# Left operands of experts 1 to 3: gathered rows transposed in phase 1, sums made on the transposes, operands loaded whole in phase 2

## The chip, the core and the metric

The kernel runs on one core of one Trainium2 chip. The metric is device time in microseconds of one execution. Engines are named as in the profile: PE (TensorE) multiplies, PEld loads its weights, DVE (VectorE), ACT (ScalarE) and POOL (GpSimd) do elementwise work, SP (SyncE) starts most of the DMAs, and POOL starts the indirect ones.

## The reference, cut to what matters

A token mixing layer is followed by a mixture of four experts. This case is about the experts:

```python
logits = flat_x @ Wg + bg                 # flat_x: layer-normed rows, 4096 x 1024
for i in range(E):                        # E = 4
    sel_p, sel_idx = top_k(score_i, 1024) # the 1024 tokens of expert i
    tok = flat_x[sel_idx]                 # 1024 x 1024
    h = gelu(tok @ W1[i])                 # W1[i]: 1024 x 4096
    y = h @ W2[i] * p                     # W2[i]: 4096 x 1024
    out = out.at[sel_idx].add(y)
```

## The kernel before, in words

Everything is fp32 in effect: each operand is split into a part `hi` (fp32r) and a rest `lo`, and a product is three matmuls, hi by hi, hi by lo and lo by hi (`product`). A split is a copy on ACT (`hi`) and a subtraction on DVE (`lo`). Both layers of an expert use a scheme of seven products per 2 x 2 block matrix (Winograd's form of Strassen's), so each left operand exists as four quadrants and three sums of quadrants.

**Phase 1** makes h. It has 16 pairs of 128-column blocks of W1 (`pair(e, p)`), each of seven steps k = 0..6 (`hidden`), each step 12 matmuls of 128x512. The right-hand side is the expert's tokens, `x_ops[k]`: for each of the seven products an x_hi and an x_lo of 128 x 4 x 512. They stay in SBUF for all 16 pairs. After each pair ACT makes four GELUs (`gelu`), POOL makes four sums of them (`h_sums`), and SP writes both to DRAM. A pair uses banks 0 to 2 or 4 to 6 of PSUM, by turns; banks 3 and 7 are free in phase 1.

**Phase 2** makes y. It has 4 groups of 7 products of 2 halves, so 56 halves `ml` (`outputs`), each of 24 matmuls of 128x512. It uses all eight banks. SP loads each half's h (`load_h`), ACT and DVE split it and the W2 operand two halves ahead, and DVE (in part ACT) adds the results into c (`evacuate`).

Every engine has its own queue, written out by hand in program order; semaphores order the engines against each other, and an instruction that waits holds up all that stand behind it in its queue.

**Where x comes from.** The tokens of expert 0 are gathered before its phase 1. For expert e + 1 the work is spread over expert e:

- In phase 1 of expert e, POOL gathers for t = 0..3 two times 128 rows into `rows0` (`gather`, L1167), behind `h_sums` of pair 6 + 2t. In pair 8 + 2t it makes the three sums and one difference (`x_sums`, into `sums0` and `rows0`), and SP writes all seven to DRAM (`stage`, L997 and L999). These are rows, not transposed.
- In phase 2 of expert e, at six places (`WINDOWS`) and once more in pair 0 of the next phase 1, PE transposes one operand each. SP loads blocks of 128x512 through a ring of three (`x_ring`, `load_x`, L992), PE transposes a block in four 128x128 pieces into a bank (`transpose_x`, L1839), and ACT and DVE split it from PSUM into `x_ops` (`split_x`). That is 28 blocks an expert, 84 in all. In each window PE transposes three blocks behind the first half of a product and one behind the second; the operand k = 5 comes in pair 0, two blocks behind step 0 and two behind step 2.

Of the kernel before, what the change touches and what calls it, by code (L numbers as in the profile page):

```python
# [20 lines left out]
P = 128  # L21
# [650 lines left out]
def feed_forward(nc, w1, w2, z_dram, out_rows, logits, ident, h_dram, xt_dram):  # L672
# [27 lines left out]
    X_ORDER = (0, 4, 5, 6, 2, 1, 3)  # L700
    BUILD = (0, 1, 2, 3, 4, 6, 5)
    WINDOWS = {(1, 0): 0, (1, 4): 1, (1, 6): 2, (2, 0): 3, (3, 4): 4, (3, 6): 5}
# [5 lines left out]
    with ExitStack() as ctx:  # L708
# [61 lines left out]
        x_ring = sb("x_ring", [P, 3, HALF], F32, second)  # L770
# [90 lines left out]
        x_in = [sem(f"x_in{s}") for s in range(3)]  # L861
# [61 lines left out]
        def block_at(e, k, t):  # L923

            return BLOCKS * e + HT * (BUILD.index(k) if e else k) + t

        def x_bank(e, k, t):

            if e == 0:
                return bank[(3, 5, 6, 7)[t]]  # L930
            if k == 5:
                return bank[(3, 7)[t % 2]]
            return bank[4 + t]
# [36 lines left out]
        def _(sp):  # L970
# [16 lines left out]
            def load_x(e, k, t):  # L987
                n = block_at(e, k, t)

                at_least(sp, x_t_done, n - 2)  # L990
                m = n - BLOCKS
                sp.dma_start(x_ring[:, m % 3], xt_dram[t, X_ORDER[k]]).then_inc(x_in[m % 3], 16)  # L992
# [20 lines left out]
            def pair(e, p):  # L1013
                n = pair_of(e, p)
                if e and p == 0:
                    load_x(e, 5, 3)
# [28 lines left out]
            def half(e, ml):  # L1045
# [33 lines left out]
                if e + 1 < E:  # L1079
                    if ml == 2:  # L1080

                        wait_staged(sp, e + 1, HT - 1)
                        for t in range(3):
                            load_x(e + 1, 0, t)
                    if (g, i) in WINDOWS and q == 1:
                        load_x(e + 1, BUILD[WINDOWS[g, i]], 3)
                    last = half_of(ml - 1)[:2] if ml else None
                    if q == 0 and last in WINDOWS:
                        for t in range(3):
                            load_x(e + 1, BUILD[WINDOWS[last] + 1], t)  # L1090
# [9 lines left out]
            for e in range(E):  # L1100
                if e:
                    for t in range(3):
                        load_x(e, 5, t)
                for p in range(PAIRS):
                    pair(e, p)
                for ml in range(HALVES):
                    half(e, ml)

        @block.gpsimd
        def _(pool):  # L1110
# [60 lines left out]
            def x_sums(e, t):  # L1171

                n = turn_of(e, t)
                x1a, x1b = rows0[:, 0, 0:HALF], rows0[:, 0, HALF:D]
                x2a, x2b = rows0[:, 1, 0:HALF], rows0[:, 1, HALF:D]
                pool.wait_ge(rows_in, 32 * (n + 1))
                pool.wait_ge(p1_mm, STEPS * pair_of(e - 1, 8 + 2 * t) + 4)
                nc.gpsimd.tensor_tensor(sums0[:, 0], x2a, x2b, ALU.add).then_inc(x_sum_done, 1)
                pool.wait_ge(x_sum_done, 4 * n + 1)
                nc.gpsimd.tensor_tensor(sums0[:, 1], sums0[:, 0], x1a, ALU.subtract).then_inc(x_sum_done, 1)  # L1180
                nc.gpsimd.tensor_tensor(x2a, x1a, x2a, ALU.subtract).then_inc(x_sum_done, 1)
                pool.wait_ge(x_sum_done, 4 * n + 3)
                nc.gpsimd.tensor_tensor(sums0[:, 2], x1b, sums0[:, 1], ALU.subtract).then_inc(x_sum_done, 1)
# [54 lines left out]
            for e in range(E):  # L1238
                for p in range(PAIRS):
                    if e + 1 < E and p >= 7 and p % 2 == 1:  # L1240
                        t = (p - 7) // 2
# [6 lines left out]
                    if e + 1 < E and p >= 8 and p % 2 == 0:  # L1248
                        x_sums(e + 1, (p - 8) // 2)
                    if p == PAIRS - 1:  # L1250
                        t_sums(e, 0, 0)
                        t_sums(e, 0, 1)
                    h_sums(e, p)
# [13 lines left out]
        def _(act):  # L1267
# [5 lines left out]
            def split_x(e, k, t):  # L1273
                if e == 0 and k == 6:
                    act.wait_ge(x_t_done, BLOCKS)
                else:
                    act.wait_ge(x_t_done, block_at(e, k, t) + 1)
                nc.scalar.copy(x_ops[k][0][:, :, t * P:(t + 1) * P],
                               x_bank(e, k, t)[:].rearrange("p (c n) -> p c n", n=P)).then_inc(x_hi_done, 1)
# [26 lines left out]
            def pair(e, p):  # L1306
# [8 lines left out]
                if e == 0 and p == 0:  # L1315
                    for k in (0, 1):
                        for t in range(HT):
                            split_x(0, k, t)
                    keep(n, 0)
                    for t in range(HT):  # L1320
                        split_x(0, 2, t)
                    keep(n, 1)
                    for t in range(HT):
                        split_x(0, 3, t)
                    keep(n, 2)
                    for t in range(HT):
                        split_x(0, 4, t)
                    for t in range(HT):
                        split_x(0, 5, t)
                    gelu(n, 0)  # L1330
                    for t in range(HT):
                        split_x(0, 6, t)
# [15 lines left out]
                if p == 0:  # L1348
                    split_x(e, 5, 0)
                    split_x(e, 5, 1)  # L1350
                if p:
                    next_w(0)
                keep(n, 1)
                if p:
                    next_w(1)
                keep(n, 2)
                if p == 0:
                    split_x(e, 5, 2)
                    split_x(e, 5, 3)
# [13 lines left out]
                next_w(4)  # L1373
                gelu(n, 2)
# [26 lines left out]
            def half(e, ml):  # L1401
                g, i, q = half_of(ml)
                last = half_of(ml - 1)[:2] if ml else None
                if q == 0 and last:
                    for t in (2, 3):
                        evacuate(e, *last, t)
                    if e + 1 < E and last in WINDOWS:
                        split_x(e + 1, BUILD[WINDOWS[last]], 3)
                if ml + 2 < HALVES:
# [5 lines left out]
                    split_v(e, ml + 2)  # L1415
                if q == 1:
                    if e + 1 < E and (g, i) in WINDOWS:
                        for t in range(3):
                            split_x(e + 1, BUILD[WINDOWS[g, i]], t)
                    for t in (0, 1):  # L1420
                        evacuate(e, g, i, t)
                if e + 1 < E:
# [5 lines left out]
                    if ml == 55:  # L1428
# [3 lines left out]
                        split_x(e + 1, BUILD[WINDOWS[g, i]], 3)  # L1432
# [13 lines left out]
        def _(dve):  # L1446
# [175 lines left out]
            def split_x(e, k, t):  # L1622
                dve.wait_ge(x_hi_done, block_at(e, k, t) + 1)
                hi, lo = x_ops[k]
                cols = slice(t * P, (t + 1) * P)
                tt(lo[:, :, cols], x_bank(e, k, t)[:].rearrange("p (c n) -> p c n", n=P), hi[:, :, cols].bitcast(F32),
                   ALU.subtract).then_inc(x_lo_done, 1)

# [23 lines left out]
            def pair(e, p):  # L1652
# [14 lines left out]
                if e == 0 and p == 0:  # L1667
                    first_x_sums(0)
                    for k in range(5):
                        for t in range(HT):  # L1670
                            split_x(0, k, t)
                    combine(e, p, 0)
                    for t in range(HT):
                        split_x(0, 5, t)
                    combine(e, p, 1)
                    for t in range(HT):
                        split_x(0, 6, t)
# [7 lines left out]
                if p == 0:  # L1685
# [3 lines left out]
                    split_x(e, 5, 0)  # L1689
                    split_x(e, 5, 1)  # L1690
                    split_x(e, 5, 2)
                    split_x(e, 5, 3)
# [58 lines left out]
            def half(e, ml):  # L1751
                g, i, q = half_of(ml)
                last = half_of(ml - 1)[:2] if ml else None
                if q == 0 and last:
                    for t in (2, 3):
                        evacuate(e, *last, t)
                    if e + 1 < E and last in WINDOWS:
                        split_x(e + 1, BUILD[WINDOWS[last]], 3)
                if ml + 2 < HALVES:
                    split_h(e, ml + 2)  # L1760
                    split_v(e, ml + 2)
                if q == 1:
                    if e + 1 < E and (g, i) in WINDOWS:
                        for t in range(3):
                            split_x(e + 1, BUILD[WINDOWS[g, i]], t)
                    for t in (0, 1):
                        evacuate(e, g, i, t)
                if e + 1 < E:
# [6 lines left out]
                    if ml == 55:  # L1775
                        split_w(n, 2)
                        split_w(n, 3)
                        split_x(e + 1, BUILD[WINDOWS[g, i]], 3)
# [16 lines left out]
        def _(pe):  # L1795
# [21 lines left out]
            def transpose_x(e, k, t):  # L1817
                n = block_at(e, k, t)
                if e:
                    m = n - BLOCKS  # L1820
                    block = x_ring[:, m % 3]
                    pe.wait_ge(x_in[m % 3], 16 * (m // 3 + 1))
                else:
                    o = X_ORDER[k]
                    pe.wait_ge(first_rows_in[t], 32)
                    if o == 2 or o >= 4:
                        pe.wait_ge(first_sum_done[t], {4: 1, 5: 2, 6: 3, 2: 4}[o])
                    block = first_rows[t][:, o // 2, HALF * (o % 2):HALF * (o % 2 + 1)] if o < 4 else first_sums[t][:, o - 4]
                if e == 0:
                    at_least(pe, x_lo_done, n - 3)  # L1830
                elif k == 5 and t < 2:
                    if t == 0:
                        wait_evac(pe, e - 1, GROUPS - 1, 6, 3)
                    else:
                        pe.wait_ge(x_lo_done, BLOCKS * (e + 1) - HT)
                elif k == 5:
                    pe.wait_ge(x_lo_done, n - 1)
                for c in range(QC):
                    last = nc.tensor.transpose(x_bank(e, k, t)[:, c * P:(c + 1) * P],  # L1839
                                               block[:, c * P:(c + 1) * P], ident[:])  # L1840
                last.then_inc(x_t_done, 1)

# [7 lines left out]
            def hidden(e, p, k):  # L1850
# [4 lines left out]
                if p == 0:  # L1855
                    pe.wait_ge(x_lo_done, block_at(e, k, HT - 1) + 1)
# [7 lines left out]
                elif e and k in (0, 1, 5):  # L1864
                    if p == 0:
# [116 lines left out]
```

## Time and profile before

| what | value |
|---|---|
| median of 3 runs | 3024.21 us (3017.47 to 3026.55) |
| the profiled execution's own time | 3029.24 us |
| its span in the profile | 3027.5 us |
| PE busy | 2785.5 us (92%), 12876 matmuls |
| DVE, ACT, POOL busy | 2251.9, 1358.9, 1408.2 us |
| mean granted clock of PE | 0.950 |

The first 500 us or so are the token mixing and the choice of tokens, where PE is busy a third to three quarters of the time. From about 570 us on, PE is 99% busy or more in nearly each fortieth of the span: the eight phases of the experts follow each other almost without a hole. A busy share of PE counts a matmul from start to modelled end (0.39 us), while consecutive ones start every 0.227 us, so starts are read here, not ends.

### The profile page before, as it was taken

Reading aid. Unit: us, or ns where it says so; the run is one execution under the profiler, and the core shown is the slowest. Engines: PE = TensorE matmul, PEld = TensorE weight load, DVE = VectorE, ACT = ScalarE, POOL = GpSimd, SP = SyncE. Lnnn points to the kernel's source line nnn. Section 1 sums busy time; section 2 is a strip of 40 time slices with the busy share of each in tenths; the row PEclk is TensorE's granted clock in tenths of the full one; section 3 lists DMA queues with packets and bytes.
Section 4 is the critical chain, followed back from the end, with each engine's and each line's share of the span. In section 5 each row is a group of like instructions: output and inputs, shape, how many; then the busy total and the mean of one; then the engine's idle time right before and its main releaser. Section 6 shows DMA issues by size and latency. Waiting matters only on the chain.

```text
span 3027.5 us, 35695 instructions
## 1 busy us (share of the span) xinstructions
PE 2785.5 (92%) x12876; PEld 2334.1 (77%) x12876; DVE 2251.9 (74%) x2549; ACT 1358.9 (45%) x1935; POOL 1408.2 (47%) x956
## 2 busy tenths in 40 slices
PE   3677754999999999999999999999999999999998
PEld 2567753788888887888888878888888888888886
DVE  7999866877687776677777766776777676667775
ACT  4787732444454434444544334445443344444332
POOL 5989723335462253355533433456433333346333
PEclk9776756999999999999999999999999999999999
DMA  4444331356655555466745474566454744454445
GB/s 167 167 176 158 140 118 58 137 176 227 244 198 178 170 141 158 153 210 213 262 159 177 127 180 153 205 229 244 163 188 138 172 153 153 153 202 164 150 151 111
DMA packets 251324, 516.68 MB, mean 171 GB/s; under 512 B 16528, under 2 KB 82064, under 8 KB 251152
## 3 DMA queue, kind: packets, MB, share of 16 engines
q1 hardware_dynamic: 237184, 480.32, 46.0%
q0 software_dynamic: 13968, 34.08, 5.2%
q8 instruction: 105, 1.72, 0.2%
q14 instruction: 67, 0.55, 0.1%
HBM read 324.56 MB, written 189.79 MB: 170 GB/s over the span
## 4 chain that ended last, share of the span: by engine, by line
PE 77%; DMA 3%; DVE 3%; POOL 1%; issue 1%; ACT 0%; SPq 0%; DVEq 0%; ACTq 0%; POOLq 0%
PE bank L1846 25%; PE bank L1848 25%; PE bank L1847 25%; DMA x_ring<-x_rows 2%; PE bank L1839 1%; POOL out_dram L1227 1%; DMA b_first<-in_L_ffn_W_dram 0%; DMA raw<-in_L_ffn_W_dram 0%; DVE over L1456 0%; DVE counts L1507 0%; DVE w_sum L1456 0%; DVE w_lo L1456 0%; DMA h_lo<-h_rows 0%; DMA raw<-z_rows,index 0%; DVE c L1744 0%
## 5 line engine op out<-in xcount | busy, mean ns | idle before, releaser
L1846 PE MATMUL bank<-x_hi,w_hi 128*128 128x512 f32 x1792 | 700.8, 391 | 4.7 <-DVE hp L1456 3.9
L1846 PE MATMUL bank<-v_hi,h_hi 128*128 128x512 f32 x1792 | 700.6, 391 | 0.0
L1848 PE MATMUL bank<-x_hi,w_lo 128*128 128x512 f32 x1792 | 698.1, 390 | 0.0
L1847 PE MATMUL bank<-x_lo,w_hi 128*128 128x512 f32 x1792 | 698.1, 390 | 0.0
L1848 PE MATMUL bank<-v_hi,h_lo 128*128 128x512 f32 x1792 | 697.8, 389 | 0.0
L1847 PE MATMUL bank<-v_lo,h_hi 128*128 128x512 f32 x1792 | 697.3, 389 | 0.0
L1456 DVE TENSOR_TENSOR h_lo<-h_lo,h_hi 128x1024 fp32r<-128x1024 f32 x224 | 328.5, 1467 | 201.7 <-ACT h_hi L1283 201.6
L1283 ACT CAST h_hi<-h_lo 128x1024 fp32r<-128x1024 f32 x224 | 235.4, 1051 | 485.9 <-DMA h_lo<-h_rows 485.5
L1846 PEld LDWEIGHTS bank<-x_hi,w_hi 128*128 128x128 f32 x1792 | 337.3, 188 | 76.5 <-issue 5.8
L1848 PEld LDWEIGHTS bank<-x_hi,w_lo 128*128 128x128 f32 x1792 | 336.9, 188 | 70.1
L1847 PEld LDWEIGHTS bank<-x_lo,w_hi 128*128 128x128 f32 x1792 | 337.3, 188 | 69.5
L1848 PEld LDWEIGHTS bank<-v_hi,h_lo 128*128 128x128 f32 x1792 | 336.4, 188 | 70.4
L1847 PEld LDWEIGHTS bank<-v_lo,h_hi 128*128 128x128 f32 x1792 | 336.6, 188 | 69.1
L1846 PEld LDWEIGHTS bank<-v_hi,h_hi 128*128 128x128 f32 x1792 | 336.4, 188 | 69.0 <-ACT h_hi L1283 0.2
L1192 POOL TENSOR_TENSOR hs<-hp 128x512 f32<-128x512 f32 x64 | 86.9, 1358 | 646.0 <-ACT hp L1304 646.0
L1744 DVE SCALAR_TENSOR_TENSOR c<-bank,weight,c 128x512 f32<-128x512 f32 x384 | 274.1, 744 | 74.4 <-PE bank L1848 74.2
L1456 DVE TENSOR_TENSOR w_lo<-w_sum,w_hi 128x512 fp32r<-128x512 f32 x256 | 222.1, 886 | 117.5 <-ACT w_hi L1271 117.3
L1218 POOL TENSOR_TENSOR ta<-b 128x512 f32<-128x512 f32 x48 | 72.5, 1543 | 491.0 <-DVE v_lo L1456 491.0
L1301 ACT ACTIVATE hp<-hp 128x512 f32<-128x512 f32 x192 | 121.5, 633 | 347.2 <-DVE hp L1456 347.2
L1295 ACT COPY kept<-bank 128x512 f32<-128x512 f32 x192 | 112.7, 587 | 309.6 <-PE bank L1848 309.6
L1456 DVE TENSOR_TENSOR w_lo<-raw,w_hi 128x512 fp32r<-128x512 f32 x192 | 139.9, 729 | 135.5 <-ACT w_hi L1271 135.3
L1456 DVE TENSOR_TENSOR w_sum<-raw 128x512 f32<-128x512 f32 x128 | 187.3, 1502 | 16.2 <-DMA raw<-in_L_ffn_W_dram 8.7
(200 smaller groups left out, 4120.6 us busy)
## 6 DMA issues: line engine op xcount, KB each, us to landing
h_lo<-h_rows SPq DMA_DIRECT2D x224, 512.0 KB, 4.1
raw<-in_L_ffn_W_dram SPq DMA_DIRECT2D x64, 1024.0 KB, 5.5
h_rows<-hs SPq DMA_DIRECT2D x64, 1024.0 KB, 4.3
b<-in_L_ffn_W_dram SPq DMA_DIRECT2D x120, 512.0 KB, 5.9
h_rows<-hp SPq DMA_DIRECT2D x64, 768.0 KB, 3.4
x_ring<-x_rows SPq DMA_DIRECT2D x84, 256.0 KB, 6.0
x_sb<-in_x_dram SPq DMA_DIRECT2D x32, 512.0 KB, 5.3
v_sb<-in_ctx_dram SPq DMA_DIRECT2D x32, 512.0 KB, 9.7
```

Source lines behind the costliest of these rows:

```text
L1192: nc.gpsimd.tensor_tensor(hs[:, 0], h21, h22, ALU.add).then_inc(h_sum_done, 1)
L1218: nc.gpsimd.tensor_tensor(out[:, r], left[:, r], right[:, r], ALU.subtract).then_inc(t_done, 1)
L1227: nc.gpsimd.indirect_dma_start(out_halves, bass.IndirectOffsetOnAxis(ap=index_half[:, e, d, s:s + 1], axis=0), quadrant[c][:, t], None, co ...
L1283: nc.scalar.copy(h_slot[ml % 4][0][:], h_slot[ml % 4][1][:].bitcast(F32)).then_inc(h_hi_done, 1)
L1295: nc.scalar.copy(kept[:, j], bank[4 * (n % 2) + (0, 1, 0)[j]][:]).then_inc(kept_done, 1)
L1301: nc.scalar.activation(hp[:, j], hp[:, j], ACT.Gelu).then_inc(gelu_done, 1)
L1456: return nc.vector.tensor_tensor(o, a, b, op)
L1744: nc.vector.scalar_tensor_tensor(target, bank[(i % 2) * 4 + t][:], weight[:, e, s:s + 1], target, ALU.mult, ALU.add).then_inc(y_dve, 1)
L1839: last = nc.tensor.transpose(x_bank(e, k, t)[:, c * P:(c + 1) * P], block[:, c * P:(c + 1) * P], ident[:])
L1846: nc.tensor.matmul(out, lh, rh, start=first, stop=False, skip_group_check=True)
L1847: nc.tensor.matmul(out, lh, rl, start=False, stop=False, skip_group_check=True)
L1848: return nc.tensor.matmul(out, ll, rh, start=False, stop=stop, skip_group_check=True)
```

## The change

The transposes move from phase 2 of expert e to its phase 1, and are made of the four gathered quadrants alone. In pair 7 + 2t, PE transposes two quadrants behind step 1 and two behind step 4 (`transpose_quad`), into banks 3 and 7, and ACT copies each back to SBUF (`copy_quad`). POOL makes the sums in pair 8 + 2t as before, now on the transposed quadrants, and waits for the copies in place of the gather. `stage` writes them so that DRAM holds each operand ready to use, in pieces of 128 fp32. In phase 2, SP loads an operand in one DMA of 1 MB straight into `x_lo` (`load_xt`), and ACT and DVE split it there in two halves (`split_xt`), at fixed halves `ml`. The ring, the windows and all transposes in phase 2 and pair 0 are gone. Expert 0 is as before.

```diff
-    WINDOWS = {(1, 0): 0, (1, 4): 1, (1, 6): 2, (2, 0): 3, (3, 4): 4, (3, 6): 5}
+    LOAD_AT = {13: 0, 17: 1, 21: 2, 25: 3, 51: 4, 53: 6, 55: 5}
+    SPLIT_AT = {16: (0, 0), 17: (0, 1), 20: (1, 0), 21: (1, 1), 24: (2, 0), 25: (2, 1), 28: (3, 0), 29: (3, 1),
+                54: (4, 0), 55: (4, 1)}
...
+            def load_xt(e, k):
+
+                sp.dma_start(x_ops[k][1][:].bitcast(F32), xt_dram[:, XT_ORDER[k]]).then_inc(xt_in[k], 16)
...
-                sp.dma_start(xt_dram[t, 0:4].rearrange("o p n -> p o n"),
-                             rows0[:].rearrange("p r (k n) -> p (r k) n", n=HALF)).then_inc(staged, 16)
-                sp.dma_start(xt_dram[t, 4:7].rearrange("o p n -> p o n"), sums0[:]).then_inc(staged, 16)
+                cols = slice(t * P, (t + 1) * P)
+                sp.dma_start(xt_dram[:, 0:3, :, cols].rearrange("p o c n -> p (o c) n"),
+                             sums0[:].rearrange("p o (c n) -> p (o c) n", n=P)).then_inc(staged, 16)
+                sp.dma_start(xt_dram[:, 3:7, :, cols].rearrange("p o c n -> p (o c) n"),
+                             rows0[:].rearrange("p r (c n) -> p (r c) n", n=P)).then_inc(staged, 16)
...
-                pool.wait_ge(rows_in, 32 * (n + 1))
+                a11, a12, a21, a22 = (quad(j) for j in range(4))
+                s1, s2, s4 = rows0[:, 1, 0:HALF], rows0[:, 1, HALF:D], sums0[:, 2]
+                pool.wait_ge(quad_copied, 4 * n + 4)
...
-                    if e + 1 < E and p >= 7 and p % 2 == 1:
-                        t = (p - 7) // 2
+                    if e + 1 < E and p >= 8 and p % 2 == 0:
+                        x_sums(e + 1, (p - 8) // 2)
+                    if p == PAIRS - 1:
+                        t_sums(e, 0, 0)
+                        t_sums(e, 0, 1)
+                    h_sums(e, p)
+                    if e + 1 < E and p >= 6 and p % 2 == 0:
+                        t = (p - 6) // 2
...
+            def split_xt(e, k, q):
+                hi, lo = x_ops[k]
+                if q == 0:
+                    act.wait_ge(xt_in[k], 16 * e)
+                nc.scalar.copy(hi[:, 2 * q:2 * q + 2], lo[:, 2 * q:2 * q + 2].bitcast(F32)).then_inc(x_hi_done, 1)
+
+            def copy_quad(e, t, j):
+
+                n = 4 * turn_of(e, t) + j
+                at_least(act, staged, 32 * turn_of(e, t))
+                act.wait_ge(quad_t_done, n + 1)
+                if j >= 2:
+                    act.wait_ge(quad_t_done, 4 * turn_of(e, t) + 2)
+                nc.scalar.copy(quad(j), quad_bank(j)[:]).then_inc(quad_copied, 1)
...
+            def transpose_quad(e, t, j):
+
+                n = turn_of(e, t)
+                pe.wait_ge(rows_in, 32 * (n + 1))
+                at_least(pe, quad_copied, 4 * n + j - 1)
+                if j < 2 and n == 0:
+                    pe.wait_ge(index_ready, E)
+                for c in range(QC):
+                    k = QC * (j % 2) + c
+                    last = nc.tensor.transpose(quad_bank(j)[:, c * P:(c + 1) * P], rows0[:, j // 2, k * P:(k + 1) * P],
+                                               ident[:])
+                last.then_inc(quad_t_done, 1)
...
                     hidden(e, p, k)
-                    if e and p == 0 and k in (0, 2):
-                        transpose_x(e, 5, k)
-                        transpose_x(e, 5, k + 1)
+                    if e + 1 < E and 7 <= p <= 13 and p % 2 == 1 and k in (1, 4):
+                        for j in ((0, 1) if k == 1 else (2, 3)):
+                            transpose_quad(e + 1, (p - 7) // 2, j)
```

Three places in the order of the instructions follow. First PE in pair 7 of expert 0, behind step 1 (`rows` is `rows0`, `bank` is bank 3 or 7). In the changed kernel:

```order
L1869 MATMUL bank<-x_hi,w_hi 128x512
L1870 MATMUL bank<-x_lo,w_hi 128x512
L1871 MATMUL bank<-x_hi,w_lo 128x512
L1862 MATMUL bank<-ident,rows 128x128 [waits index_ready,rows_in]
L1862 MATMUL bank<-ident,rows 128x128 x3
L1862 MATMUL bank<-ident,rows 128x128 [waits index_ready,rows_in]
L1862 MATMUL bank<-ident,rows 128x128 x3
L1869 MATMUL bank<-x_hi,w_hi 128x512 [waits kept_done,w_lo_done,w_hi_done]
```

In the kernel before, step 2 follows step 1 at this place with nothing between:

```order
L1846 MATMUL bank<-x_hi,w_hi 128x512
L1847 MATMUL bank<-x_lo,w_hi 128x512
L1848 MATMUL bank<-x_hi,w_lo 128x512
L1846 MATMUL bank<-x_hi,w_hi 128x512 [waits kept_done,w_lo_done,w_hi_done]
L1847 MATMUL bank<-x_lo,w_hi 128x512
```

PE's queue now holds a wait for the gather (`rows_in`) ahead of step 2. Second, POOL from `h_sums` of pair 6 on, in the changed kernel (L1201 to L1206 are `h_sums`, L1176 the gather, L1187 to L1192 `x_sums`):

```order
L1201 TENSOR_TENSOR hs<-hp 128x512 [waits gelu_done,sums_out]
L1203 TENSOR_TENSOR hs<-hs,hp 128x512 [waits h_sum_done]
L1204 TENSOR_TENSOR hs<-hp 128x512
L1206 TENSOR_TENSOR hs<-hp,hs 128x512 [waits h_sum_done]
L1176 DMA rows<-z_rows,index 128x1024 [waits index_ready]
L1176 DMA rows<-z_rows,index 128x1024
L1201 TENSOR_TENSOR hs<-hp 128x512 [waits gelu_done,sums_out]
```

And the same stretch of POOL before:

```order
L1192 TENSOR_TENSOR hs<-hp 128x512 [waits gelu_done,sums_out]
L1194 TENSOR_TENSOR hs<-hs,hp 128x512 [waits h_sum_done]
L1195 TENSOR_TENSOR hs<-hp 128x512
L1197 TENSOR_TENSOR hs<-hp,hs 128x512 [waits h_sum_done]
L1167 DMA rows<-z_rows,index 128x1024 [waits index_ready]
L1167 DMA rows<-z_rows,index 128x1024
L1192 TENSOR_TENSOR hs<-hp 128x512 [waits gelu_done,sums_out]
```

The gather stands where it stood, behind the sums of pair 6 (8, 10, 12 for the later t), although its line in the source moved. Third, PE in phase 2 of expert 0 at its first window, before the change (`x_in` is the ring's load, `y_dve` the bank's release):

```order
L1846 MATMUL bank<-v_hi,h_hi 128x512
L1847 MATMUL bank<-v_lo,h_hi 128x512
L1848 MATMUL bank<-v_hi,h_lo 128x512
L1839 MATMUL bank<-ident,x_ring 128x128 [waits x_in0,y_dve]
L1839 MATMUL bank<-ident,x_ring 128x128 x3
L1839 MATMUL bank<-ident,x_ring 128x128 [waits x_in1,y_dve]
```

None of these L1839 rows is left in phase 2: its matmuls follow each other throughout.

## Rows read from the trace of the kernel before

**Rows 1.** The page: the chain that ended last, by line.
```profile
PE bank L1846 25%; PE bank L1848 25%; PE bank L1847 25%; DMA x_ring<-x_rows 2%; PE bank L1839 1%; POOL out_dram L1227 1%; DMA b_first<-in_L_ffn_W_dram 0%; DMA raw<-in_L_ffn_W_dram 0%; DVE over L1456 0%; DVE counts L1507 0%; DVE w_sum L1456 0%; DVE w_lo L1456 0%; DMA h_lo<-h_rows 0%; DMA raw<-z_rows,index 0%; DVE c L1744 0%
```

**Rows 2.** Who PE waited for, 820 to 2420 us: total, times, longest.
```profile
PE bank L1839 <- DMA x_ring<-x_rows: 9.1, 8, 2.3
PE bank L1846 <- DVE hp L1456: 1.0, 2, 0.8
PE bank L1839 <- DVE c L1744: 0.7, 1, 0.7
```

**Rows 3.** Busy time by stretch: phase 2 of experts 0, 1, 2, 3.
```profile
core 0: us, PE busy (x) PEld busy (x) DVE busy (x) ACT busy (x) POOL busy (x), PEclk, DMA share, GB/s
827.60:1145.00 317.40, 316.00 (x1442) 262.07 (x1440) 246.18 (x235) 137.67 (x154) 144.67 (x82) 1.00 0.56 176
1456.80:1774.90 318.10, 315.99 (x1441) 262.03 (x1440) 245.36 (x235) 137.91 (x154) 142.65 (x82) 1.00 0.56 175
2084.40:2401.40 317.00, 315.87 (x1442) 262.00 (x1440) 244.71 (x233) 137.89 (x154) 139.17 (x80) 1.00 0.55 178
2708.80:3013.60 304.80, 304.80 (x1345) 252.08 (x1344) 231.95 (x205) 124.62 (x127) 149.91 (x82) 1.00 0.51 157
```

**Rows 4.** PE in order of time, in pair 0 of two phases 1.
```profile
1147.56 0.39 PE L1848 MATMUL bank<-x_hi,w_lo 128*128 128x512 f32 x1
1150.25 2.05 PE L1839 MATMUL bank<-ident,x_ring 128*128 128x128 f32 x8 [2.30 <-DMA x_ring<-x_rows]
1151.95 0.78 PE L1846 MATMUL bank<-x_hi,w_hi 128*128 128x512 f32 x1
...
1158.06 0.40 PE L1848 MATMUL bank<-x_hi,w_lo 128*128 128x512 f32 x1
...
1159.09 0.47 PE L1846 MATMUL bank<-x_hi,w_hi 128*128 128x512 f32 x1
...
1777.52 0.39 PE L1848 MATMUL bank<-x_hi,w_lo 128*128 128x512 f32 x1
...
1781.09 0.47 PE L1846 MATMUL bank<-x_hi,w_hi 128*128 128x512 f32 x1
```

**Rows 5.** POOL in order of time, from the end of pair 8.
```profile
694.73 1.29 POOL L1192 TENSOR_TENSOR hs<-hp 128x512 f32<-128x512 f32 x1 [3.06 <-ACT hp L1304]
...
702.80 1.00 POOL L1167 DMA_INDIRECT rows<-z_rows,index  x1 [0.30 <-issue]
```

**Rows 6.** Line 1167, the 24 gathers of experts 1 to 3: landing.
```profile
DMA to landing us min/median/max: 6.7/7.3/8.3
```

**Rows 7.** ACT in order of time, steps 0 and 1 of pair 9.
```profile
696.77 0.59 ACT L1295 COPY kept<-bank 128x512 f32<-128x512 f32 x1 [1.67 <-PE bank L1848]
...
699.49 0.59 ACT L1295 COPY kept<-bank 128x512 f32<-128x512 f32 x1 [1.61 <-PE bank L1848]
```

**Rows 8.** Busy time by stretch, after two holes of PE (columns as in group 3).
```profile
484.00:500.00 16.00, 3.35 (x12) 2.15 (x12) 10.82 (x18) 5.07 (x9) 10.48 (x10) 0.50 0.74 262
...
504.00:506.00 2.00, 2.00 (x10) 1.73 (x9) 1.68 (x3) 1.09 (x2) 2.00 (x2) 0.72 0.00 0
...
553.40:556.40 3.00, 2.91 (x7) 2.36 (x8) 2.92 (x4) 1.64 (x3) 0.00 (x0) 0.52 0.00 0
```

**Rows 9.** SP: the stage of t = 0; its landing; packets of 1 KB, then 2 KB.
```profile
691.70 0.36 SPq L997 DMA_DIRECT2D x_rows<-rows  x1
...
x_rows<-sums SPq DMA_DIRECT2D x1, 768.0 KB, 6.1
...
q1 hardware_dynamic: 966, 0.98, 76.7%
...
q1 hardware_dynamic: 400, 0.79, 58.8%
```

**Rows 10.** Groups of instructions: the splits of h and of x on DVE.
```profile
L1456 DVE TENSOR_TENSOR h_lo<-h_lo,h_hi 128x1024 fp32r<-128x1024 f32 x224 | 328.5, 1467 | 201.7 <-ACT h_hi L1283 201.6
L1456 DVE TENSOR_TENSOR x_lo<-bank,x_hi 128x512 fp32r<-128x512 f32 x112 | 71.9, 682 | 48.8 <-ACT x_hi L1278 48.8
```

More of the change, by code:

```diff
@@ L860, in feed_forward @@
         staged = sem("staged")
-        x_in = [sem(f"x_in{s}") for s in range(3)]
+        quad_t_done = sem("quad_t_done")
+        quad_copied = sem("quad_copied")
+        xt_in = [sem(f"xt_in{k}") for k in range(STEPS)]
         x_t_done = sem("x_t_done")
@@ L921, in wait_staged, with block_at, half_at, x_bank @@
             engine.wait_ge(staged, 32 * (turn_of(e, t) + 1))
[L923 to L933, printed above, removed]
+        def block_at(k, t):
+            return HT * k + t
+        def half_at(e, k, q):
+            return BLOCKS + 2 * STEPS * (e - 1) + 2 * BUILD.index(k) + q
+        def x_bank(t):
+            return bank[(3, 5, 6, 7)[t]]
+        def quad(j):
+            return (sums0[:, 0], sums0[:, 1], rows0[:, 0, 0:HALF], rows0[:, 0, HALF:D])[j]
+        def quad_bank(j):
+            return bank[(3, 7)[j % 2]]
         def prepared(engine, e, g, i):
@@ L1079, in half @@
                 if e + 1 < E:
[L1080 to L1090, printed above, removed]
+                    if ml in LOAD_AT:
+                        k = LOAD_AT[ml]
+                        if k == 0:
+                            wait_staged(sp, e + 1, HT - 1)
+                            prepared(sp, e, 0, 0)
+                            sp.wait_ge(t_done, 16 * group_of(e, 0) + 4)
+                        if k == 4:
+                            prepared(sp, e, GROUPS - 1, 4)
+                        if k == 6:
+                            prepared(sp, e, GROUPS - 1, 5)
+                            sp.wait_ge(t_done, 16 * group_of(e, GROUPS - 1) + 16)
+                        if k == 5:
+                            prepared(sp, e, GROUPS - 1, 6)
+                        load_xt(e + 1, k)
                     if ml == 53:
@@ L1353, in pair @@
                 keep(n, 1)
+                quads = e + 1 < E and 7 <= p <= 13 and p % 2 == 1
+                if quads:
+                    copy_quad(e + 1, (p - 7) // 2, 0)
+                    copy_quad(e + 1, (p - 7) // 2, 1)
                 if p:
@@ L1415, in half @@
                     split_v(e, ml + 2)
+                if e + 1 < E and ml in SPLIT_AT:
+                    split_xt(e + 1, *SPLIT_AT[ml])
                 if q == 1:
-                    if e + 1 < E and (g, i) in WINDOWS:
-                        for t in range(3):
-                            split_x(e + 1, BUILD[WINDOWS[g, i]], t)
                     for t in (0, 1):
@@ L1761, in half @@
                     split_v(e, ml + 2)
+                if e + 1 < E and ml in SPLIT_AT:
+                    split_xt(e + 1, *SPLIT_AT[ml])
                 if q == 1:
-                    if e + 1 < E and (g, i) in WINDOWS:
-                        for t in range(3):
-                            split_x(e + 1, BUILD[WINDOWS[g, i]], t)
                     for t in (0, 1):
@@ L1815, in lists, with transpose_x @@
                 last.then_inc(slots_ready, 1)
[L1817 to L1837, printed above, removed]
+            def transpose_x(k, t):
+                o = X_ORDER[k]
+                pe.wait_ge(first_rows_in[t], 32)
+                if o == 2 or o >= 4:
+                    pe.wait_ge(first_sum_done[t], {4: 1, 5: 2, 6: 3, 2: 4}[o])
+                at_least(pe, x_lo_done, block_at(k, t) - 3)
+                block = first_rows[t][:, o // 2, HALF * (o % 2):HALF * (o % 2 + 1)] if o < 4 else first_sums[t][:, o - 4]
@@ L1918, in outputs @@
                             pe.wait_ge(combined, 3 * (pair_of(e, PAIRS - 2 + i) + 1))
-                        if i % 2 and e + 1 < E:
-                            built = [w for at, w in WINDOWS.items() if at < (g, i)]
-                            if built:
-                                pe.wait_ge(x_lo_done, BLOCKS * (e + 1) + HT * max(built) + t + 1)
                     for r in range(2):
```

115 lines of the change are left out of this document (41 added, 74 removed).

## The prediction

> **What bounds the kernel now.** I read the chain of work that ended last first. It is PE's three matmul lines in three quarters of the span, and only two other parts of it bear on this change: the loads into the ring with 2% and the transposes themselves with 1% [rows 1]. That 2% is not what PE lost. The chain follows a load beside which PE was multiplying. The view of who PE waited for has PE waiting 9.1 us for the ring in 8 waits, and 0.7 us once for a bank, in the 1600 us that hold all 84 blocks [rows 2]. So PE is the bound and is nearly gapless, and what the change can give is PE time: transposes and their few holes. It is also why any new wait in PE's queue costs its full length.
>
> **What it removes.** Expert 3 has no windows, so its phase 2 is the control: 304.8 us against 317.4, 318.1 and 317.0 us for the others [rows 3]. The 24 blocks in each of the three phases thus cost 12.6, 13.3 and 12.2 us, 38.1 us together, holes included. Pair 0 has two places of eight transposes for each expert. A place costs the distance of the starts around it less one matmul (0.23 us): 1151.95 - 1147.56 - 0.23 = 4.2 us with its wait, 1159.09 - 1158.06 - 0.23 = 0.8 us without one, and 1781.09 - 1777.52 - 0.23 = 3.3 us for expert 2 [rows 4]. Expert 3's first place I put at 0.8 + 0.7 = 1.5 us, by the wait for the bank [rows 2], and the two other second places at 0.8. That is 4.2 + 3.3 + 1.5 + 3 x 0.8 = 11.4 us. Removed in all: **49.5 us**.
>
> **What it adds on PE.** 3 experts x 4 t x 2 places = 24 places of eight transposes, at 0.8 us: **+19.2 us**. Were there no waits, this would leave -30.3 us.
>
> **The new wait.** Behind step 1 of pair 7 + 2t PE now waits for the gather of that t, and everything behind it in PE's queue waits too, that is step 2 on. The gather is not issued earlier than before: on POOL it stands behind the sums of the pair that has just ended, in both orders. These sums start only when the last GELU of that pair is there (694.73, about 1 us into pair 9), and the second gather is issued at 702.80 [rows 5]. It lands 6.7 to 8.3 us after its issue, 7.3 in the median [rows 6], so at 710.1. ACT's copy of step 1's result, released by PE, marks the end of step 1 of pair 9: 699.49, one step of 2.72 us after that of step 0 [rows 7]. PE is ready for the transposes 710.1 - 699.5 = 10.6 us before the rows are. In the kernel before nobody needs them until the sums of the next pair, so this lateness never showed. I expect twelve such waits, all alike, since the twelve sit at the same place of their pairs: 12 x 10.6 = 127.2 us. Nothing on POOL is moved by PE's wait: the sums of the pair before are already done, and later ones shift along with PE.
>
> **The clock behind the wait.** In 484 to 500 us PE worked 3.35 of 16 us at half clock (1.2 of 2.4 GHz), and in 504 to 506 us, fully busy again, it still had 0.72; after a hole of 2.9 us before 553.4 it ran 3 us at 0.52 [rows 8]. Half speed for 3 us loses 1.5 us, for 4.6 us 2.3 us. A hole of 10.6 us lies between the two: 1.7 us each, 12 x 1.7 = **20.4 us**. With the wait itself: **+147.6 us**.
>
> **The write of the operands.** `stage` writes 1.75 MB for each t, before in pieces of 2 KB, now of 512 B: 128 x 28 = 3584 pieces. The gather of t = 1 to 3 waits for the stage of the t before, because both use `rows0`. Before, it was issued at 691.70 and landed 692.1 + 6.1 = 698.2 [rows 9], ahead of the gather at 702.8. Its 896 pieces take 4.7 us on 16 engines at 85 ns each (0.588 x 3.6 us x 16 / 400, in 673.9 to 677.5), and 1.8 us are fixed. A piece of 1 KB takes 52 ns (0.767 x 4.1 us x 16 / 966, in 677.9 to 682) [rows 9]. A straight line through the two gives 36 ns for 512 B and a landing at 691.7 + 1.8 + 8.0 = 701.5, and later where the h writes and the next weight load share the engines. At 52 ns it is 705 or later; at the 2 KB rate by bytes, 21 ns, it stays at 698. The first gather of a pair is issued 1.5 us before the second, so the delay of the gather is 0 to 9 us. I take 3 us, by the straight line and some sharing: 9 x 3 = **+27 us**. The Trainium skill (DMA: Bandwidth & Descriptors, Specifications) gives 512 B as the least size for line rate, which would mean the 21 ns case and none of these 27 us. The rows speak against it, as 1 KB pieces already take more than half of the time of 2 KB ones.
>
> **What is hidden, and the rest.** ACT makes 16 copies of quadrants an expert and 14 halves of splits in place of 28 blocks; it is busy 138 of 317 us in phase 2 [rows 3]. DVE splits 14 halves at 1.47 us where it split 28 blocks at 0.68 us [rows 10], 20.6 against 19.0 us an expert, in a phase where it has 70 us spare and works two halves of 5.4 us ahead. At two halves in a row it falls behind by about 1 us and has 10.9 of lead. Were this cover gone, PE would lose some 1 us at each of ten halves. The 1 MB loads replace the same bytes in blocks and are issued two to three halves (11 to 16 us) ahead of their splits. At the two changes of phase there is no slack: PE already waits 1.0 us in two places for `hp`, behind a chain with the first W2 load in it [rows 1, 2]. The last stage, now slower, runs into that load, and in pair 0 the splits of two operands stand ahead of the combines that step 6 waits for. I allow 0 to 3 us per expert, and take 5 us in all.
>
> **The sum**, against the profiled execution: 3029.2 - 49.5 + 19.2 + 147.6 + 27 + 5 = 3178.5 us. That execution lies 5.0 us above the median of the runs, so for the median **3174 us**, 5% slower.
>
> **The rivals.**
> - *The wait isn't there, and the change is faster.* The gather would have to be on time; what the windows cost is then all that counts: 3029.2 - 30.3 + 5 - 5 = 2999 us. For it: the source moves the gather ahead, and PE's time in phase 2 does fall. Against it: POOL's rows stand as before and its issue is 3.3 us behind the end of step 1 even without the landing. It decides at 30.3 / 12 = 2.5 us a wait, clock included; the rows give 12.3.
> - *The small pieces cost nothing.* The stage lands by 698, and the gathers of t = 1 to 3 go out as before: 3174 - 27 = 3147 us. For it, the 2 KB rate by bytes; against it, the 1 KB packets.
> - *The small pieces cost as much as 1 KB ones.* The gather is 8 us late in nine cases: 3174 + 9 x 5 = 3219 us.
> - *The waits come, but shorter*, if GELUs and sums run quicker beside an idle PE or the rows land quicker; twelve of 8 us with the clock would give 2999 + 96 = 3095 us. The work ahead of the gather is done while PE still multiplies, and the quickest of 24 landings took 6.7 us [rows 6], so little speaks for it.
>
> **How the numbers follow.** Forecast 60%, small pieces free 20%, as dear as 1 KB 10%, no wait 6%, partly hidden 4%. From the second case, with landings at 6.7 us (-7), a clock cost of 1.5 (-2) and nothing at the changes of phase (-5), the low end is about 3130. From the first, with the stage 6 us late (+27), 2.3 us for the clock (+7), landings near 8.3 (+12) and 9 us at the changes (+4), the high end is about 3225. A measurement of this kernel can tell 0.3% (9 us) from no change; faster by that 6%, within it 2%, slower 92%.
>
> **What the profile of the changed kernel would show.** PE waiting twelve times some 10 to 14 us at L1862 for rows from z_rows, in t = 1 to 3 longer than in t = 0 by the stage's part; a clock near 0.5 for 3 to 5 us behind each; pairs 7, 9, 11 and 13 of 33 us and the others of 19; phases 2 of experts 0 to 2 of 305 us as expert 3's; the stage landing 10 us and more after its issue. The prediction is wrong if the rows land before 702, or if phase 2 doesn't shrink to 305 us because the splits or 1 MB loads come late.

## The result and the profile after

The changed kernel takes 3191.38 us in the median of 4 runs (3188.86 to 3195.05), the kernel before 3025.38 us in the same comparison: 1.055 times as long, interval 1.053 to 1.057. The forecast was 3174 us in a range of 3130 to 3225. The profiled execution took 3195.05 us, 165.8 more than that of before.

First the page of the changed kernel, the chain that ended last by line, which answers to [rows 1]:

```profile
PE bank L1869 23%; PE bank L1871 23%; PE bank L1870 23%; DMA rows<-z_rows,index 3%; PE bank L1862 1%; DVE w_sum L1480 1%; POOL hs L1204 1%; POOL hs L1203 1%; POOL hs L1206 1%; DVE hp L1480 1%; POOL hs L1201 1%; DVE w_lo L1480 1%; DMA h_lo<-h_rows 1%; DMA b_first<-in_L_ffn_W_dram 1%; POOL rows L1176 0%
```

The ring is gone from the chain, the gather from z_rows has come in with 3%, and with it the sums of h on POOL (L1201 to L1206) that stand ahead of it. Who PE waited for from 560 us on, against [rows 2] (total, times, longest):

```profile
PE bank L1862 <- DMA rows<-z_rows,index: 141.6, 12, 12.4
PE bank L1869 <- DVE c L1773: 11.1, 6, 3.3
PE bank L1869 <- DVE hp L1480: 5.9, 6, 2.3
```

Twelve waits for the gather, 11.8 us each. Then the eight phases by stretch, first the four phases 2 as in [rows 3] (us, then the busy times, PEclk, DMA share and GB/s):

```profile
900.40:1209.00 308.60, 305.10 (x1346) 252.02 (x1344) 242.80 (x219) 136.56 (x142) 142.53 (x79) 1.00 0.57 180
1580.20:1888.80 308.60, 305.13 (x1345) 251.90 (x1344) 245.63 (x220) 137.09 (x143) 146.07 (x80) 1.00 0.57 184
2260.40:2569.60 309.20, 305.12 (x1345) 251.90 (x1344) 246.79 (x220) 136.79 (x143) 145.57 (x80) 1.00 0.57 183
2876.30:3181.10 304.80, 304.80 (x1345) 251.92 (x1344) 233.58 (x206) 124.43 (x127) 148.74 (x83) 1.00 0.52 158
```

The first three have lost their 96 transposes each and are 8.8, 9.5 and 7.8 us shorter, 26.1 us together. They still are 3.8 to 4.4 us longer than expert 3's: nearly all of that is PE's wait for c, 0.7 to 0.8 us at half 28 and 2.8 to 3.3 us at the change to the next phase 1. The four phases 1 of the changed kernel, and then of the kernel before:

```profile
506.90:900.40 393.50, 340.47 (x1587) 280.35 (x1585) 238.51 (x292) 144.59 (x258) 133.15 (x93) 0.92 0.45 150
1209.00:1580.20 371.20, 322.77 (x1409) 266.19 (x1410) 211.28 (x228) 136.59 (x239) 131.64 (x89) 0.93 0.49 159
1888.80:2260.40 371.60, 322.35 (x1409) 265.91 (x1410) 211.32 (x228) 136.59 (x239) 130.41 (x89) 0.93 0.49 160
2569.60:2876.30 306.70, 306.34 (x1344) 253.17 (x1345) 206.01 (x227) 128.04 (x223) 99.01 (x64) 1.00 0.46 154
```
```profile
504.40:827.60 323.20, 319.43 (x1523) 263.87 (x1522) 237.56 (x292) 135.34 (x241) 130.32 (x92) 0.99 0.52 178
1145.00:1456.80 311.80, 308.68 (x1363) 255.16 (x1362) 208.04 (x226) 127.77 (x226) 127.55 (x87) 0.99 0.57 193
1774.90:2084.40 309.50, 307.31 (x1364) 253.96 (x1363) 208.00 (x226) 127.73 (x226) 127.57 (x87) 1.00 0.57 193
2401.40:2708.80 307.40, 306.71 (x1363) 253.96 (x1361) 205.33 (x229) 127.69 (x226) 99.58 (x64) 1.00 0.47 156
```

They have grown by 70.3, 59.4 and 62.1 us, and the fourth, which has no quadrants to transpose, is 0.7 us shorter: +191.1 us. With -26.1 us in phase 2 that is 165.0 of the 165.8 us. The mean clock of the three is down from 0.99 or more to 0.92 and 0.93.

One of the twelve waits, in PE's own order of time (start, duration, and in brackets the idle time before and its end):

```profile
664.88 0.39 PE L1871 MATMUL bank<-x_hi,w_lo 128*128 128x512 f32 x1
675.77 1.97 PE L1862 MATMUL bank<-ident,rows 128*128 128x128 f32 x8 [10.51 <-DMA rows<-z_rows,index]
677.39 0.78 PE L1869 MATMUL bank<-x_hi,w_hi 128*128 128x512 f32 x1
...
680.95 0.63 PE L1871 MATMUL bank<-x_hi,w_lo 128*128 128x512 f32 x1
681.38 0.44 PE L1869 MATMUL bank<-x_hi,w_hi 128*128 128x512 f32 x1
```

Behind the hole the matmuls start every 0.43 us in place of 0.23, the half clock, until 681.4. The eight transposes are slowed as well: they take 1.62 us (675.77 to 677.39), where a place without a hole costs 0.8.

### The profile page after: what moved, and what is told of

It reads as the page before. It is cut to its first block, busy times and chain, and to the rows that moved or that the text cites. A ratio compares the mean times of both kernels' runs of the same rounds, so it can differ in the third digit from the quotient of the medians.

```text
span 3193.2 us, 35222 instructions
## 1 busy us (share of the span) xinstructions
PE 2810.1 (88%) x12732; PEld 2348.6 (74%) x12732; DVE 2260.1 (71%) x2507; ACT 1383.0 (43%) x1941; POOL 1422.4 (45%) x956
## 4 chain that ended last, share of the span: by engine, by line
PE 71%; DVE 5%; DMA 4%; POOL 3%; issue 2%; ACT 1%; DVEq 0%; SPq 0%; POOLq 0%; ACTq 0%
PE bank L1869 23%; PE bank L1871 23%; PE bank L1870 23%; DMA rows<-z_rows,index 3%; PE bank L1862 1%; DVE w_sum L1480 1%; POOL hs L1204 1%; POOL hs L1203 1%; POOL hs L1206 1%; DVE hp L1480 1%; POOL hs L1201 1%; DVE w_lo L1480 1%; DMA h_lo<-h_rows 1%; DMA b_first<-in_L_ffn_W_dram 1%; POOL rows L1176 0%
## 5 line engine op out<-in xcount | busy, mean ns | idle before, releaser
L1869 PE MATMUL bank<-x_hi,w_hi 128*128 128x512 f32 x1792 | 712.9, 398 | 18.3 <-DVE c L1773 8.9
L1870 PE MATMUL bank<-x_lo,w_hi 128*128 128x512 f32 x1792 | 706.9, 394 | 0.0
L1871 PE MATMUL bank<-x_hi,w_lo 128*128 128x512 f32 x1792 | 705.9, 394 | 0.0
L1480 DVE TENSOR_TENSOR h_lo<-h_lo,h_hi 128x1024 fp32r<-128x1024 f32 x224 | 337.9, 1509 | 211.7 <-ACT h_hi L1304 211.6
L1201 POOL TENSOR_TENSOR hs<-hp 128x512 f32<-128x512 f32 x64 | 86.8, 1356 | 827.9 <-ACT hp L1325 827.9
```

What stands on the lines that cost most here:

```text
L1201: nc.gpsimd.tensor_tensor(hs[:, 0], h21, h22, ALU.add).then_inc(h_sum_done, 1)
L1480: return nc.vector.tensor_tensor(o, a, b, op)
L1869: nc.tensor.matmul(out, lh, rh, start=first, stop=False, skip_group_check=True)
L1870: nc.tensor.matmul(out, lh, rl, start=False, stop=False, skip_group_check=True)
L1871: return nc.tensor.matmul(out, ll, rh, start=False, stop=stop, skip_group_check=True)
```

## The experiments

All times are medians, each beside the kernel before on the same chip: 3024.25 us in the first four runs, 3024.76 us in the last four.

**The wait alone.** To the kernel before, only the wait is added:

```diff
                     hidden(e, p, k)
+                    if e + 1 < E and 7 <= p <= 13 and p % 2 == 1 and k == 1:
+                        pe.wait_ge(rows_in, 32 * (turn_of(e + 1, (p - 7) // 2) + 1))
```

> The kernel before with one thing added: PE waits for the gather of turn t behind step 1 of pair 7 + 2t of experts 0 to 2 (12 waits), and does nothing with the rows. No transpose is moved. If that wait is what costs, it should cost what it does in the changed kernel at t = 0, where the stage has no part: about 10.4 us each, and some 2 us of half clock behind each, so 12 x 12.4 = 149 us, 3174 us. If the time of the changed kernel comes from the copies, the small pieces of the stage or the 1 MB loads, this kernel stays well under 3100 us.

Measured: 3184.32 us, ratio 1.0524 (1.0495 to 1.0552). Who PE waited for:

```profile
PE bank L1846 <- DMA rows<-z_rows,index: 127.3, 12, 11.0
PE bank L1839 <- DMA x_ring<-x_rows: 5.9, 6, 1.3
PE bank L1846 <- DVE c L1744: 4.1, 1, 4.1
```

The waits are 10.6 us each, and all twelve are alike, the later t too. The time grew by 160 us, 33 us more than they make. In the three phases 1 where they lie, read from the starts, it grew by 153.9 us, which leaves 26.6 us, 2.2 us a hole, for the slow clock behind them. So the wait explains the loss by itself, without a transpose moved. Of the other 6 us, 4.1 are the wait for c. It lies at the last change of phase, behind a block of W1 that took 15.65 us to land, in a kernel that has no 1 MB load of x:

```profile
2540.90 15.65 DMA raw<-in_L_ffn_W_dram
```

**The transposes one pair later.** The quadrants go behind steps 0 and 2 of pair 8 + 2t, and the copies move with them in ACT's queue (not shown):

```diff
-                    if e + 1 < E and 7 <= p <= 13 and p % 2 == 1 and k in (1, 4):
-                        for j in ((0, 1) if k == 1 else (2, 3)):
-                            transpose_quad(e + 1, (p - 7) // 2, j)
+                    if e + 1 < E and 8 <= p <= 14 and p % 2 == 0 and k in (0, 2):
+                        for j in ((0, 1) if k == 0 else (2, 3)):
+                            transpose_quad(e + 1, (p - 8) // 2, j)
```

> The changed kernel with the transposes of the quadrants one pair later: behind steps 0 and 2 of pair 8 + 2t, when the rows have long landed, and ACT's copies with them. If the wait for the gather is the cause, its 141.6 us go, and about 2.2 us of half clock for each of the 12: 3191 - 168 = 3023 us, level with the kernel before. If the wait only moves (the sums are made later, the stage and the gather of the next t slip, and PE waits again), it ends above 3050 us.

Measured: 3022.77 us, ratio 0.9991 (0.9977 to 1.0006), no difference from the kernel before. All that PE waited for:

```profile
PE bank L1869 <- DVE c L1773: 9.4, 6, 4.0
PE bank L1869 <- DVE hp L1480: 6.7, 6, 2.6
```

No wait for the gather is left, and none took its place. What is left are 16.1 us for c and hp, about what the changed kernel has as well (17.0); they use up half of the 30.3 us that the transposes should give. Some 5 us more are slow clock behind three of them (1.7 us each by the starts). From the first matmul of phase 1 to the last of phase 2 the profiled execution is 6 us shorter than that of the kernel before (2502.8 against 2508.9); the medians differ by 1.5 us, within their spread.

**The gather earlier.** On POOL the gather stands ahead of `h_sums` of pair 6 + 2t:

```diff
-                    h_sums(e, p)
                     if e + 1 < E and p >= 6 and p % 2 == 0:
...
                             gather(e + 1, t)
+                    h_sums(e, p)
```

> The changed kernel with each gather ahead of the sums of h of pair 6 + 2t on POOL in place of behind them. For t = 0 the gather goes out some 7.5 us earlier (the GELU's 1 us and four sums), so PE waits 3 us in place of 10.4. For t = 1 to 3 it needs the stage of the t before, which lands only 1.7 us ahead of the present issue, so PE waits 10.6 in place of 12.3. Together 3 x 7.5 + 9 x 1.7 = 38 us less, 3153 us. If the stage weren't the limit, all twelve would gain 7.5 us, and it would be 3101 us.

Measured: 3130.04 us, ratio 1.0357 (1.0329 to 1.0386). PE's waits, and POOL at t = 1:

```profile
PE bank L1862 <- DMA rows<-z_rows,index: 85.7, 9, 9.9
```
```profile
698.95 0.96 POOL L1176 DMA_INDIRECT rows<-z_rows,index  x1 [8.10 <-DMA x_cols<-rows]
700.22 0.94 POOL L1176 DMA_INDIRECT rows<-z_rows,index  x1 [0.30 <-issue]
```

The gain was 61 us and not 38; the waits for the gather make 55.9 of it. Three of them, those of t = 0, are gone altogether. I had put the gather 7.5 us earlier, by the GELU and the four sums. But ahead of the sums of pair 6 it waits for nothing of that pair: it went out while pair 6 was still running, 12.5 us earlier than in the changed kernel (counted from the first matmul of phase 1, 149.6 against 162.1 us). The other nine are 9.5 us in place of 12.3: there POOL sits and waits for the stage of the t before (the bracket), so the stage is the limit, as expected, but by less than I had put it. Moving the gather alone can't bring these nine to zero; whether an earlier `x_sums` would was not run.

**The pieces of the stage.** The stage writes 2 KB pieces as before, and the load takes the small ones, in four DMAs in place of one (ACT's wait for it is counted accordingly, not shown):

```diff
-                sp.dma_start(x_ops[k][1][:].bitcast(F32), xt_dram[:, XT_ORDER[k]]).then_inc(xt_in[k], 16)
+                for c in range(QC):
+                    sp.dma_start(x_ops[k][1][:, c].bitcast(F32).rearrange("p (t n) -> p t n", n=P),
+                                 xt_dram[:, XT_ORDER[k], :, c * P:(c + 1) * P]).then_inc(xt_in[k], 16)
...
+                sp.dma_start(xt_dram[:, 0:3, t], sums0[:]).then_inc(staged, 16)
+                sp.dma_start(xt_dram[:, 3:7, t],
+                             rows0[:].rearrange("p r (k n) -> p (r k) n", n=HALF)).then_inc(staged, 16)
```

> The changed kernel with the stage in pieces of 2 KB as before, and each 1 MB load in four of 256 KB whose pieces are 512 B, so that the small pieces are on the side of the load. If the small pieces of the stage lengthen the waits of t = 1 to 3 from 10.4 to 12.3 us and the waits for hp at the end of phase 1, 9 x 1.9 + 4 = 21 us go: 3170 us. If they have nothing to do with it, the time stays 3191 us. The loads may be slower: the waits for c at the end of phase 2 then grow from 3 us each.

Measured: 3183.71 us, ratio 1.0522 (1.0492 to 1.0552), 8 us less than the changed kernel where 21 were expected; the intervals of the two overlap, so the verdict rests on the trace:

```profile
PE bank L1862 <- DMA rows<-z_rows,index: 125.9, 12, 10.9
PE bank L1869 <- DVE c L1773: 17.3, 6, 5.2
PE bank L1869 <- DVE hp L1480: 3.4, 6, 1.0
```

The waits for the gather fall by 15.7 us to 10.5 each, and those for hp by 2.5 us, but those for c grow by 6.2 us, 4.2 of them at half 28. So the small pieces of the stage are what made the waits of t = 1 to 3 longer: with 2 KB pieces they are like those of t = 0. That the waits for c grow because the loads now have the small pieces is likely, but the run doesn't separate the pieces from the four DMAs.

**The order of the loads at the end of phase 2,** on top of the later transposes: W1's block first, operand 6 behind it, operand 5 after half 54.

```diff
-    LOAD_AT = {13: 0, 17: 1, 21: 2, 25: 3, 51: 4, 53: 6, 55: 5}
+    LOAD_AT = {13: 0, 17: 1, 21: 2, 25: 3, 51: 4}
...
                         wait_half(sp, e, 52)
                         load_w1(e + 1, 0)
+                        prepared(sp, e, GROUPS - 1, 5)
+                        sp.wait_ge(t_done, 16 * group_of(e, GROUPS - 1) + 16)
+                        load_xt(e + 1, 6)
...
                         wait_half(sp, e, 54)
+                        prepared(sp, e, GROUPS - 1, 6)
+                        load_xt(e + 1, 5)
                         load_w1(e + 1, 1)
```

> The kernel with the later transposes, and at the end of phase 2 SP loads the next W1 block at once in half 53, the operand k = 6 behind it and the operand k = 5 only after half 54. If the waits of PE for c at the change of phase (1.0, 4.0 and 2.3 us) come from the 1 MB loads of x that share the DMA engines with W1's block, they go, some 7 to 9 us with the slow clock: 3014 us. If they come from DVE's own work, the time stays 3023 us. A load of k = 5 that is late for its split would show as a wait at step 5 of pair 0.

Measured: 3011.96 us, ratio 0.9957 (0.9941 to 0.9973).

```profile
PE bank L1869 <- DVE hp L1480: 7.0, 6, 2.7
PE bank L1869 <- DVE c L1773: 2.2, 3, 0.8
```

Of the 9.4 us for c, 7.2 are gone, those at the three changes of phase, and the interval is clear of that of the later transposes alone. In the changed kernel the W1 block of that place took 13.2, 13.3 and 13.7 us to land, in the kernel before, where only blocks of 256 KB went beside it, 7.7, 8.1 and 11.3, and here 8.9, 9.9 and 7.1. So the 1 MB loads beside it are what made the block late at each change. They aren't the only thing that can: the kernel with the wait alone had one such block at 15.65 us, and two of the three runs below have one such wait again.

**One load off the W2 loads.** The load of operand 3 goes from half 25 to 27, its splits to 32 and 33:

```diff
-    LOAD_AT = {13: 0, 17: 1, 21: 2, 25: 3, 51: 4}
+    LOAD_AT = {13: 0, 17: 1, 21: 2, 27: 3, 51: 4}
```

> As the run with the new order of loads, and the load of operand k = 3 moved from half 25, where W2 loads are issued as well, to half 27, its splits from halves 28 and 29 to 32 and 33. PE's three waits of 0.7 us for c at half 28 should go, 2 us; more than that isn't expected: 3012 us. If they come from DVE's splits and not from the late load of h, they appear at another half.

Measured: 3004.41 us, ratio 0.9932 (0.9919 to 0.9944). The three waits at half 28, which are all that the order of the loads had left for c, are gone, and none appears at another half. But 7.6 us for 2 us of waits is more than this explains, and the profiled execution shows no such gain (3008.4 us against 3007.6); it has one wait of 2.5 us for c at a change of phase, behind a W1 block of 12.9 us. The two intervals overlap. Single executions also differ in what no edit here touches: the stretch ahead of the first phase 1 took 498.5 us in this profile and up to 508.7 us in the others. I take the shift to be worth its 2 us and leave the rest open.

**The first W2 load ahead of the write,** on top of the order of the loads, without the shift:

```diff
                     load_h(e, 0)
+                    sp.wait_ge(p1_mm, STEPS * n + 1)
+                    load_w2(e, 0, 0)
                 if p:
                     spill_sums(e, p - 1)
...
                 if p == PAIRS - 1:
-                    sp.wait_ge(p1_mm, STEPS * n + 1)
-                    load_w2(e, 0, 0)
```

> As the run with the new order of loads, and in pair 15 SP issues the first W2 load as soon as step 0 is over, ahead of the write of the sums of h of pair 14, which is ready some 6 us later. If PE's waits for hp at step 6 of pair 15 (2.2, 1.0 and 2.6 us) come from that load landing late behind the stage's small pieces, they go, 6 to 9 us with the slow clock: 3006 us. If the stage alone makes the load slow, half of it stays.

Measured: 3006.66 us, ratio 0.9941 (0.9928 to 0.9954).

```profile
PE bank L1869 <- DVE c L1773: 2.5, 3, 1.0
PE bank L1869 <- DVE v_lo L1480: 1.8, 2, 1.0
PE bank L1869 <- DVE hp L1480: 1.0, 3, 0.3
```

The waits for hp at the end of phase 1 are gone, 6 us, and two small ones for the split of a W2 operand come in: 5.3 us gained of 6 to 9 expected. The intervals of the two overlap, so here too the verdict rests on the waits. The chain of the changed kernel shows the load at that place landing 8.70 us after its issue, where it was 6.60 us before:

```profile
884.16 8.70 DMA b_first<-in_L_ffn_W_dram
```
```profile
815.01 6.60 DMA b_first<-in_L_ffn_W_dram
```

The stage itself had landed at 882.9, ahead of this issue. What went beside the load were the writes and loads of h, issued behind the stage and still under way; that the stage's pieces had delayed these is my reading. It fits the run with 2 KB pieces, whose waits for hp are 3.4 us in place of 5.9.

**All together.**

> The later transposes with all three changes of loads: W1's block first, k = 3 off the W2 loads, the first W2 load of phase 2 ahead of the write. With no waits left but the 0.34 us at step 6 of pair 0, PE has the 49.5 us of removed work less 19.2 us of added work: 3024 - 30 = 2994 us at best, 3004 us if a few microseconds of clock stay lost. If it isn't below 3010 us, the price of the transposes or of what they displace was read wrongly from the trace.

Measured: 3003.42 us, ratio 0.9932 (0.9919 to 0.9945). This version beats both kernels: 21 us (0.7%, clear of noise) less than the kernel before, 188 less than the changed one. It is not clear of the run with the shift alone, whose ratio is the same. The best case of 2994 us wasn't reached. From the first matmul of phase 1 to the last of phase 2 its profiled execution took 2486.3 us, against 2508.9 in the kernel before, 22.6 us less; of the 30.3 us that the transposes should give, 4.6 are waits that are left, 2.1 of them once more for c at a change of phase.

## Why the prediction was right, and where its steps and sizes were off

The time lay in the range, and the place, the count and the cause of the waits for the gather were as forecast. The way in which the write of the operands costs time was not, and one of the prediction's own signs of being wrong did come in: the phases 2 shrank to 308.6 to 309.2 us and not to 305.

- **What bounds the kernel.** Right: PE was nearly gapless, and a wait in its queue cost its full length. 9.1 us of waits for the ring had been all that there was to win beside the transposes.
- **What it removes.** 38.1 us were forecast for the phases 2. Measured are 26.1 us, or 37.2 without the 11.1 us for c, which are a new wait and not a wrong price. The sign named late splits or late 1 MB loads. Neither was late: at the changes of phase the 1 MB loads made W1's block late, as the order of the loads showed, and at half 28 the wait went with the load of operand 3.
- **The new wait.** 10.6 us forecast. The wait alone gave 10.6, and the changed kernel 10.4 for t = 0. Here the forecast came from reading two rows of the trace of before against each other: the issue of the gather [rows 5] and the end of the step behind which PE would need it [rows 7].
- **The clock behind it.** Under-sized: 1.7 us a hole forecast, 2.2 us measured with the wait alone, 26.6 us in place of 20.4. The forecast went by 1.5 us for 3 us of half speed and 2.3 for 4.6; the rows shown don't give the 4.6, which in that trace is PE's work from 500.5 to the return of the full clock at about 505.1. In the changed kernel the balance of the phases 1 (191.1 us, less 141.6 for the gather, 4.9 more for hp, 19.2 added and 11.4 removed) leaves 36.8 us. Read from the starts, about 19 us of it are matmuls at the half clock behind the twelve holes, about 10 us the transposes that stand first behind each (1.62 us where the sum has 0.8), some 5 us the slow clock behind the waits for c and hp, and 2 us the difference between an idle time and a distance of starts. The sum priced the transposes at full speed, though it put the holes just ahead of half of them.
- **The write of the operands.** The size was near, 27 us forecast and 17 measured (nine waits of 12.3 against three of 10.4), but it came in another way, so that the size was near is in part luck. I had the gather issued later, held by the stage. It was not: its second half went out at 721.96, 3.4 us behind the end of the step, as before, and the stage had landed at 711.3 + 7.5 = 718.8, 7.5 us after its issue and not 10 or more. What grew is the landing of the gather, from 7.3 to 8.4 us in the median of 24, and only for t = 1 to 3 (8.3 to 8.9 us, against 6.7 to 7.1 for t = 0). The run with 2 KB pieces has 7.2 us, so the small pieces are the cause; that it goes through the h write and the weight load, which were queued behind the stage, is my reading.
- **The line through the packets.** A piece of 512 B took 29 ns (1.013 x 3.0 us x 16 / 1677, below), between my 36 and the 21 of a rate by bytes.

```profile
q1 hardware_dynamic: 1677, 0.85, 101.3%
```

  The least size for line rate that the Trainium skill (DMA: Bandwidth & Descriptors, Specifications) gives is thus not borne out here: 512 B in 29 ns is 17.7 GB/s an engine, 2 KB in 85 ns 24.1 GB/s [rows 9]. Had it held, by 21 ns the stage would have been 1.8 us shorter (3584 x 8 ns / 16).
- **The rest.** The term that was furthest off for its size: 5 us, 16.0 measured (8.9 for c and 4.9 more for hp at the changes of phase, 2.2 for c at half 28). I had seen the chain for hp and called it without slack, and still priced it too low. The 1 MB loads I had only asked to be in time for their own splits; what they do to W1's block and to the W2 loads beside them I had not counted.

The errors add to the 17 us by which the median lay above the forecast: +11 for the rest, +16 for the slow clock and what it does to the transposes, -10 for the write. They would have added to 27 us had the write's cost come out as forecast, and the time would still have lain in the range.

## What to carry to other kernels

When a wait is put into the queue of the engine that bounds the kernel, read two times in the old trace: when the engine would come to it, and when what it waits for lands there, even if nobody waited for it so far. Work that was spread thin over a phase to hide it can be concentrated only where its inputs are early; one pair later the same transposes brought no wait for the gather. And one large load in place of many small ones needs its own place in the order, since an urgent load beside it can take the loss.

## What the runs showed of the hardware

Behind a hole of 10.6 us the half clock (1.2 of 2.4 GHz) lasted 5.7 us with matmuls alone (677.6 to 683.3 in the run with the wait alone) and 5.6 us where eight transposes came first (675.8 to 681.4). The excess of starts over 0.227 us behind the twelve holes of the run with the wait alone added to anything from 1.6 to 2.7 us, so one hole is no measure of the price. SP, too, was slowed by small pieces: the issue of the h write behind the stage took 3.17 us on its queue (3.0 to 3.2 in all twelve), where it had taken 0.36; in the run with 2 KB pieces, which writes the two parts in the same order, it took 0.36 to 0.60.

```profile
711.29 0.66 SPq L1009 DMA_DIRECT2D x_cols<-rows  x1
712.70 3.17 SPq L1016 DMA_DIRECT2D h_rows<-hp  x1
```
